# Order of sorted units and dense pair jobs in the last group of a two-layer mixture-of-experts kernel

**Profiler page.** One profiled execution on the slowest core, in us unless ns is written; L12 is line 12 of the kernel. 1 busy time (PEld: TensorE's weight loads), 2 busy tenths in 40 slices (PEclk: granted clock), 3 DMA queues, 4 the chain that ended last, 5 costly groups with the idle time before them and its releaser, 6 DMA issues.

```text
span 425.3 us, 7364 instructions
## 1 busy us (share of the span) xinstructions
PE 413.8 (97%) x2456; PEld 360.6 (85%) x2456; DVE 344.0 (81%) x1073; ACT 182.6 (43%) x358; POOL 168.9 (40%) x196
## 2 busy tenths in 40 slices
PE   8999999999999999999999999999999999999992
PEld 6688888978889988878889989788889888999872
DVE  6799998898997678989966888899779666668785
ACT  4745454443263536342536143524462253524130
POOL 1556369642136102510154716010720064455662
PEclk9999999999999999999999999999999999999998
DMA  8992699970771220000021300000202933522278
GB/s 275 414 317 97 192 277 279 280 192 0 105 132 64 83 68 0 2 0 2 12 88 42 108 2 0 2 2 0 88 13 72 262 124 117 150 74 88 76 217 289
DMA packets 32453, 48.97 MB, mean 115 GB/s; under 512 B 2728, under 2 KB 26560, under 8 KB 31904
## 3 DMA queue, kind: packets, MB, share of 16 engines
q1 hardware_dynamic: 26128, 36.27, 28.0%
q0 software_dynamic: 5296, 11.42, 10.5%
q10 hardware_dynamic: 992, 0.81, 0.6%
HBM read 24.83 MB, written 23.66 MB: 114 GB/s over the span
## 4 chain that ended last, share of the span: by engine, by line
PE 81%; DVE 9%; DMA 4%; issue 2%; POOL 1%; ACT 1%; DVEq 0%; SPq 0%; POOLq 0%
PE D L740 25%; PE G L740 21%; PE U L740 21%; PE M L740 8%; DMA fetched<-returned 3%; PE D L771 1%; DVE mid_lo L1388 1%; PE M L890 1%; DVE mid L1511 1%; DVE rows L1525 1%; DVE carry_gain L1762 1%; PE M L865 1%; DMA rows<-x 1%; DVE gamma L1764 1%; PE M L763 1%
## 5 line engine op out<-in xcount | busy, mean ns | idle before, releaser
L740 PE MATMUL D<-w_hi,mid_hi 128*128 128x256 f32 x260 | 74.2, 285 | 0.2 <-DVE rows L1525 0.2
L740 PE MATMUL D<-w_hi,mid_lo 128*128 128x256 f32 x260 | 73.5, 283 | 0.0
L740 PE MATMUL D<-w_lo,mid_hi 128*128 128x256 f32 x260 | 73.5, 283 | 0.0
L1131 ACT ACTIVATE mid<-G 128x512 f32<-128x512 f32 x64 | 38.0, 596 | 69.7 <-PE G L740 44.3
L1511 DVE TENSOR_TENSOR mid<-mid,U 128x512 f32<-128x512 f32 x64 | 43.0, 684 | 22.7 <-PE U L740 10.2
L1525 DVE SCALAR_TENSOR_TENSOR rows<-D,weight,rows 128x256 f32<-128x256 f32 x128 | 54.0, 476 | 8.8 <-remote 6.3
L566 POOL TENSOR_TENSOR w_lo<-w_raw,w_hi 128x512 fp32r<-128x512 f32 x35 | 50.3, 1469 | 23.0 <-ACT w_hi L1098 12.2
L1098 ACT ACTIVATE mid_hi<-mid 128x512 fp32r<-128x512 f32 x64 | 39.9, 631 | 38.8 <-DVE mid L1511 37.0
L1388 DVE TENSOR_TENSOR mid_lo<-mid,mid_hi 128x512 fp32r<-128x512 f32 x64 | 49.4, 793 | 4.6 <-ACT mid_hi L1098 3.3
L740 PEld LDWEIGHTS D<-w_hi,mid_hi 128*128 128x128 f32 x260 | 49.7, 191 | 2.1 <-issue 1.3
L740 PE MATMUL G<-xT_hi,w_hi 128*128 128x512 f32 x126 | 50.2, 398 | 0.3 <-POOL w_lo L566 0.3
(11 more groups left out here) (360 smaller groups left out, 939.3 us busy)
## 6 DMA issues: line engine op xcount, KB each, us to landing
sorted_rows<-weighted SPq DMA_DIRECT2D x8, 1542.0 KB, 19.3
stage<-sorted_rows SPq DMA_DIRECT2D x31, 128.5 KB, 2.5
w_raw<-weights SPq DMA_DIRECT2D x2, 1280.0 KB, 14.9
w_raw<-weights SPq DMA_DIRECT2D x2, 1024.0 KB, 23.8
w_raw<-opposite POOLq DMA_DIRECT2D x2, 1024.0 KB
fetched<-returned SPq DMA_DIRECT2D x4, 512.0 KB, 7.2
rows<-x SPq DMA_DIRECT2D x7, 256.0 KB, 3.3
w_raw<-weights SPq DMA_DIRECT2D x2, 768.0 KB, 8.7
```

The source lines that it names most:

```text
L740: ins = nc.tensor.matmul(out_ap, a, b, start=(first and n == 0), stop=(last and n == 3 * len(pairs) - 1))
L1131: nc.scalar.activation(mid[:, c, :], GU[2 * c][:, :], ACT.Silu).then_inc(silu_ready, 1)
```

**Old kernel.**

- median time: 425.29 us
- profiled execution, span: 425.3 us
- TensorE matmul busy: 413.8 us (97%)
- VectorE busy: 344.0 us (81%)
- ScalarE busy: 182.6 us (43%)
- GpSimd busy: 168.9 us (40%)
- chain that ended last: PE 81%, DVE 9%, DMA 4%, issue 2%
- granted TensorE clock, 375 to 420 us: 1.00

**Task.**

```python
logits = jnp.einsum('td,de->te', xf, gate_w.T)
top_w, top_i = jax.lax.top_k(logits, 2)
top_w = jax.nn.softmax(top_w)
gates = zeros.at[arange(T)[:, None], top_i].set(top_w)        # 2 of 8 experts per token
y = jnp.einsum('td,edo->eto', xf, expert_w) + expert_b[:, None, :]
out = jnp.einsum('te,eto->to', gates, y)
x = x + attn(xn) + out       # attn: sigmoid(r) * decayed cumulative sum of k*v, normed, times Wo
```

**Patch.** In the last group's TensorE program the four pair jobs that stood between units 12 to 15 go behind the last unit's transpose: job 0 stands ahead of the last unit's product, the other fifteen behind it. On VectorE the first three pair additions, which stood between the low parts of units 13 to 15, go behind the last low part; the low parts of units 13, 14 and 15 each stand one place further ahead among the attention steps.

```diff
@@ TensorE, last group
                     unit_product(9, owners)
                     unit(11, owners)
                     for u in range(12, UNITS):
-                        expert_pair(g, u - 12)
                         unit(u, owners)
-                    expert_pair(g, 4)
+                    expert_pair(g, 0)
                     unit_product(UNITS - 1, owners)
-                    for job in range(5, JOBS):
+                    for job in range(1, JOBS):
                         expert_pair(g, job)
                         if job == 6:
                             pe.wait_ge(unit_evicted, UNITS)
@@ VectorE, last group
                     unit_low(11)
                     attention_half_end(g, 0)
                     unit_low(12)
+                    unit_low(13)
                     attention_half_scan(g, 1)
-                    pair_add(g, 0)
-                    unit_low(13)
+                    unit_low(14)
                     attention_half_end(g, 1)
-                    pair_add(g, 1)
-                    unit_low(14)
+                    unit_low(15)
                     moments_start(g)
-                    pair_add(g, 2)
-                    unit_low(15)
-                    for job in range(3, JOBS):
+                    for job in range(JOBS):
                         pair_add(g, job)
                         if job == 5:
                             moments_middle(g)
```

**Estimate beforehand.** Sorted branch (scatters, fetches) and dense branch (gapless TensorE, VectorE's additions) were taken to reach the end together. VectorE's end: 421.16 + 1.3 - 0.7 - 0.8 = 421.0; with 0.2 us from stores, about -0.3 us: 425.0 us, range 423.9 to 426.4.

**Outcome.** The edit hardly moved the run time (+0.31%).

The changed kernel takes 426.88 us (median of six, 426.8 to 427.04) against 425.56 us for the kernel before, measured beside it: 1.3 us slower, ratio 1.0031 with a 95% interval of 1.002 to 1.0043. The forecast was 425.0 us with a range to 426.4.

The account below looks back on a forecast made before the run.

Parts of the forecast that it names:

- The scatters would begin 4.4 us earlier: GpSimd's scatters, limited by its pace of 1.27 us each: the last begins near 398.8 instead of 403.2, mostly off the path.
- TensorE would lose 1.3 us at unit 12's product: TensorE between the units: ready for unit 12's product at 386.4, but that unit's low part ends at 387.7.
- Every later pair job and the projection would move back by the same amount: TensorE behind the units: pair jobs and output projection shift by 1.3 us, so VectorE's last job ends 1.3 us later.
- VectorE would get back 0.73 us of waiting for fetched rows and 0.8 us on its first fetched sum: VectorE's end: the wait goes, and its first fetched sum no longer overlaps a GpSimd addition, about 0.8 us.
- The stores would meet an emptier queue: Stores behind VectorE's last sums: a slightly less crowded queue, an estimated gain of 0.2 us.
- The way to slower: Units wait on low parts behind the second attention scan; TensorE loses 2.5 us, 426.4 us; chance of slower 0.24.

**Why the prediction was wrong.**

The kernel before was profiled twice. The execution that the prediction read was longer than usual (span 425.3 us; 26 others had 423.5 to 424.2); the second profile, at 423.6 us, is typical, and the differences below are taken against it.

The cause of the slower time, outright: two losses that the new order makes together, a hole on TensorE and a hold of VectorE by GpSimd. Without the pair jobs between the units TensorE ran into low parts that were not ready (waits of 0.74 and 0.51 us), and VectorE's short steps for the attention's gains, late by that hole, ran into GpSimd's addition of fetched rows, which came earlier (407.18 instead of 408.26 us); two steps took 0.42 and 1.22 us instead of 0.16. With the hole filled and the addition held back until the gains were ready, the kernel took 425.11 us against 426.88, no slower than before the change (425.52); with the hole alone filled 426.49, with the addition alone held back 426.34. Two GpSimd subtractions put on the same VectorE steps in the unchanged kernel cost 4.2 us: together with the two additions right behind them they held one step for 5.08 us, and TensorE then waited 4.03 us.

**The scatters would begin 4.4 us earlier, the last at 398.8.** Missed. It began at 400.70. The pace of 1.27 us was right, but one gap of 2.29 us stands ahead of the third scatter from the end in the changed kernel and in the unchanged one alike. Beside 402.17 in a typical execution of the kernel before, the gain is 1.5 us. That the scatters had left the path was right, but they also set when GpSimd's first addition of fetched rows begins, and that mattered (below).

**TensorE would lose 1.3 us at unit 12's product.** The idle times sum to 1.25 us, though 0.74 of them stood at unit 11's product already. The term was under-sized all the same. Without a wait, a unit's product begins 0.35 us after the transpose of the next unit begins, well before that one's recorded end. TensorE in the changed kernel:

```profile
383.71 0.60 PE L890 MATMUL M<-ident,stage 128*128 128x128 f32 x4
385.05 0.38 PE L740 MATMUL D<-w_hi 128*128 x1 [0.74 <-DVE w_lo L1387]
...
386.58 0.60 PE L890 MATMUL M<-ident,stage 128*128 128x128 f32 x4
387.68 0.38 PE L740 MATMUL D<-w_hi 128*128 x1 [0.51 <-DVE w_lo L1387]
...
389.21 0.60 PE L890 MATMUL M<-ident,stage 128*128 128x128 f32 x4
389.56 0.36 PE L740 MATMUL D<-w_hi 128*128 x1
```

From start to start it was 1.34 and 1.10 us at the two waits, so they cost 0.99 and 0.75 us and not 0.74 and 0.51; unit 14's product lost another 0.2 us. Job 5 begins 1.84 us later than in the second profile of the kernel before (400.51 against 398.67 us). With one pair job back in the hole it began 1.2 us earlier.

**Every later pair job and the projection would move back by the same amount, and VectorE's last job would end 1.3 us later.** This is the step that failed: a hold of VectorE by GpSimd had no term in the sum. VectorE's short steps and GpSimd's first addition moved towards each other, one 1.8 us later and the other 1.1 us earlier. In the typical execution of the kernel before the addition begins 0.16 us ahead of the end of the last step; the forecast had no word on how the two lie to each other. The gains took 3.64 us instead of 2.36, and VectorE's last pair addition ended at 417.94 instead of 415.35 us, 2.6 us later: 1.8 from TensorE and 1.3 from the hold, less 0.5 that slack took up. The rows of the first profile, the execution that the prediction read, would have raised the question:

```profile
406.33 0.16 DVE L1362 TENSOR_SCALAR newton<-D 128x2 f32<-128x2 f32 x1 [0.47 <-PE D L951]
```

```profile
409.45 2.54 POOL L678 TENSOR_TENSOR sums_gate<-sums_gate,fetched 128x512 f32<-128x512 f32 x2 [1.61 <-DMA fetched<-returned]
```

With the steps 1.3 us later and the addition 4.4 us earlier, as forecast, the addition would have ended at 407.6, just as the steps begin (an estimate from these rows). It came later, because the scatters did, and lay on them.

**VectorE would get back 0.73 us of waiting for fetched rows and 0.8 us on its first fetched sum.** Missed. Both numbers were true of the one execution that was read. In the second profile the last sums begin without a wait and the first sum takes 0.68 us, so that there was nothing to get back; after the change that sum takes 1.06 us, as GpSimd's second addition (416.28 to 418.82) now lies under its start at 418.32. VectorE ends at 422.17 instead of 419.32 us, 2.85 us later.

**The stores would meet an emptier queue, worth 0.2 us.** The direction was right and the size was not. The DMA engines' throughput in 40 slices of the stretch from 400 to 426 us, in the kernel before (second profile) and then in the changed one:

```profile
GB/s 25 82 114 107 101 139 63 0 95 271 296 221 328 328 227 246 265 271 277 284 284 258 271 284 265 284 353 405 394 389 400 386 410 405 186 0 0 0 0 0
```

```profile
GB/s 19 208 13 208 0 0 195 347 176 151 347 328 258 246 252 296 277 296 265 252 284 277 265 271 69 0 0 0 233 260 367 375 353 388 337 378 381 154 0 0
```

Before, the fetches run into the stores without a pause; after, three slices are empty between them, and a store lands after 2.3 us in the median instead of 3.7. From VectorE's last sum to the end of the span it is 3.0 us instead of 4.3. No run looked into the stores alone, so that the pause is the reason is not shown. It gives back 1.25 of the 2.85 us and leaves the 1.6 us between the two spans (1.3 us between the medians, within the spread of single executions).

**The way to slower: 2.5 us lost on TensorE by waits on low parts behind the second scan, 426.4 us.** The time was close by coincidence: behind the second scan (388.63 to 389.89 us) only unit 14's product lost 0.2 us, TensorE lost 1.8 us in all, and the rest was the hold on VectorE.

**What to carry to other kernels.**

When work on one engine is moved, ask of every pair of VectorE and GpSimd operations behind it whether they come to lie over each other: a chain of short dependent VectorE steps on SBUF is a bad place for a GpSimd operation, as a step of 0.16 us that meets one waits for the rest of it, here up to 1.2 us each. Judge two entangled losses by removing both as well as each, since here the removal of one was worth 0.39 us, of the other 0.54, and of both 1.77. And take a wait as a reserve only if a second execution of the same kernel shows it too.

**What the runs showed of the hardware.**

- A VectorE step of 0.16 us was held 5.08 us while GpSimd ran four additions or subtractions in a row; it did not get in between them. With two GpSimd additions one step got through between them (0.42, then 1.22 us). GpSimd's own operations have records of 1.28 us alone and of 1.70 to 1.77 us in the first case, but these overlap each other: the four took 5.15 us, 1.29 each, so GpSimd lost nothing. Pair additions, which read one operand from PSUM and one from SBUF, kept their 1.00 us for two beside every GpSimd operation.
- After its wait of 4.03 us behind that hold, TensorE's granted clock was 0.50, the lower of its two levels, 1.2 GHz, from 414.1 to 417.1 us, and two pair jobs took 2.93 and 2.38 us instead of 1.36. That was the slowest of four executions (430.48 us, mean clock 0.989); two others had a mean clock of 0.996, as the kernel before has, and took 429.59 us, so the clock is not what made the kernel slower. The waits of 0.51 and 0.74 us in the changed kernel did not lower it, nor did one of 1.20 us with the hole filled.
- The gap of 2.29 or 2.30 us in front of the third scatter from the end stood in all six kernels, whatever the order. No run looked for its cause; the profile of the kernel before puts it down to the eviction of the last unit, which was not it, as in the changed kernel that gap ends 2.5 us after the eviction.
